# Two graph layers on 2048 nodes: degrees off VectorE, residuals and lone rows off GpSimd, units of four blocks

## The edit

Degrees: ScalarE sums the parts with an activation that accumulates, one row earlier than VectorE did, and GpSimd clamps before its power. Residuals: x of a graph sits in one of three rotating arrays `nodes`, which becomes x1 and then the output in place; VectorE adds both layers straight from PSUM, and the parts of the layer-0 addition also give the sums of the layer norm. Tiles stand in the order `AT` in these arrays, so that the copies need no permuted views. Lone rows: TensorE multiplies `hidden` with the flags, and ScalarE adds the mean as the bias of the copy of `acc1`. Units have four blocks and not eight (40 a graph instead of 24, five buffers instead of three), while the gate product takes a whole block row (16 a graph instead of 24).

```diff
+AT = [8 * (t // 8) + 2 * (t % 4) + t // 4 % 2 for t in range(TILES)]
+TILE_AT = [AT.index(n) for n in range(TILES)]
+
+
+UNIT = 4
+REUSE = TILES // 2
 UNITS = [(r, c, min(c + UNIT, TILES)) for r in range(TILES) for c in range(r, TILES, UNIT)]
 UNITS_OF = [[n for n, (row, _, _) in enumerate(UNITS) if row == r] for r in range(TILES)]
-PAIR_SLOTS = 3
+PAIR_SLOTS = 5
 ADJT_SLOTS = 4
...
+K_IN = {r: [r] if r >= REUSE else [r + 1] if r + 1 < REUSE else [] for r in range(TILES)}
+
...
+            def store_out(b):
+                sp.wait_ge(s_drained, work_base(b + 1) + (W_OUT if b + 1 < BATCH else 0) + 2)
+                sp.dma_start(out[b, :, :], nodes[b % NODE_SLOTS][:, :]).then_inc(s_stored, 16)
...
             def invert_degree(b, r):
 
+                pool.wait_ge(s_degp, TILES * b + r + 1)
+                nc.gpsimd.tensor_scalar(deg[:, r:r + 1], deg[:, r:r + 1], 1e-12, None, ALU.max).then_inc(s_degc, 1)
                 pool.wait_ge(s_degc, TILES * b + r + 1)
-                nc.gpsimd.tensor_tensor(deg_inv[:, r:r + 1], deg[:, r:r + 1], minus_half[:, r:r + 1],
+                nc.gpsimd.tensor_tensor(deg_inv[:, AT[r]:AT[r] + 1], deg[:, r:r + 1], minus_half[:, r:r + 1],
                                         ALU.pow).then_inc(s_deg, 1)
 
...
-            def add_layer0(b):
...
-                nc.gpsimd.tensor_tensor(x1_next, x_norm[:, :], x_in[:, :], ALU.add).then_inc(s_x1, 1)
...
-            def lone(b):
...
-                    d = lone_sum[:, :] if w == CH else hidden[:, 0:w]
-                    nc.gpsimd.tensor_tensor(d, hidden[:, 0:w], hidden[:, w:2 * w],
-                                            ALU.add).then_inc(s_lsm if w == CH else s_lone, 1)
-                    n, w = n + 1, w // 2
-
-            def add_layer1(b, relu_at):
-
-                pool.wait_ge(s_drained, relu_at)
-                res = left[:, AGG_T:AGG_T + ROW]
-                nc.gpsimd.tensor_tensor(res, res, x1[:, :], ALU.add).then_inc(s_out, 1)
-
-            def move_x1(b):
-
-                if b > 0:
-                    pool.wait_ge(s_out, b)
-                nc.gpsimd.tensor_tensor(x1[:, :], x1_next, one[:, 0:1].to_broadcast([P, ROW]),
-                                        ALU.mult).then_inc(s_x1m, 1)
-
             def step(b, l0, more):
...
-            def k_unit(b, n):
...
-                k = k_rows[:, K_AT[r] + at:K_AT[r] + at + w]
-                nc.vector.tensor_tensor_reduce(k, k,
-                                               gate[:, GATE_AT[r] + at:GATE_AT[r] + at + w],
-                                               0.5, 0.0, ALU.mult, ALU.add,
-                                               deg_part[:, col:col + 1]).then_inc(s_k, 1)
-
-            def degree(b, r):
-
-                if r >= 1:
-                    dve.wait_ge(s_drained, work_base(b) + TURN_AT[r] + TURNS[r])
-                dve.wait_ge(s_k, len(UNITS) * b + UNITS_OF[r][-1] + 1)
-                first = 6 * r + (1 if r >= UNIT else 0)
-                nc.vector.tensor_reduce(deg[:, r:r + 1], deg_part[:, first:6 * r + 2 + TURNS[r]], AX_X,
-                                        ALU.add).then_inc(s_degp, 1)
-                dve.wait_ge(s_degp, TILES * b + r + 1)
-                nc.vector.tensor_scalar(deg[:, r:r + 1], deg[:, r:r + 1], 1e-12, None, ALU.max).then_inc(s_degc, 1)
+                w = (TILES - r) * P
+                k = k_rows[:, K_AT[r]:K_AT[r] + w]
+                nc.vector.tensor_tensor_reduce(k, k, gate[:, GATE_AT[r]:GATE_AT[r] + w], 0.5, 0.0, ALU.mult, ALU.add,
+                                               deg_part[:, 5 * r:5 * r + 1]).then_inc(s_k, 1)
 
             def make_k(b, rows):
                 for r in rows:
-                    for n in UNITS_OF[r]:
-                        k_unit(b, n)
-
-            def mean(n, source):
-                nc.vector.tensor_reduce(ln_mean[:, :], tch(source), AX_X, ALU.add).then_inc(s_lsum, 1)
-                dve.wait_ge(s_lsum, n + 1)
+                    k_row(b, r)
+
+            def add_layer0(b):
+
+                x1 = nodes[b % NODE_SLOTS]
+                dve.wait_ge(s_x, 16 * (b + 1))
+                dve.wait_ge(s_deg, TILES * (b + 1))
+                for m in range(2):
+                    dve.wait_ge(s_filled, work_base(b) + W_AGG + m + 1)
+                    for t in range(8):
+                        n = 8 * m + t
+                        x1_made = nc.vector.scalar_tensor_tensor(
+                            x1[:, n * CH:(n + 1) * CH], bank(W_AGG + m)[:, t * CH:(t + 1) * CH], deg_inv[:, n:n + 1],
+                            x1[:, n * CH:(n + 1) * CH], ALU.mult, ALU.add, ln_mean[:, n:n + 1])
+                    x1_made.then_inc(s_drained, 1)
+
+            def mean_x(b):
+
+                dve.wait_ge(s_x, 16 * (b + 1))
+                nc.vector.tensor_reduce(ln_mean[:, :], tch(nodes[b % NODE_SLOTS][:, :]), AX_X, ALU.add).then_inc(s_lsum, 1)
+                dve.wait_ge(s_lsum, b + 1)
+                nc.vector.tensor_scalar(ln_mean[:, :], ln_mean[:, :], 1.0 / CH, None, ALU.mult).then_inc(s_mean, 1)
+
+            def mean_x1(b):
+
+                dve.wait_ge(s_drained, work_base(b) + W_AGG + 2)
                 nc.vector.tensor_scalar(ln_mean[:, :], ln_mean[:, :], 1.0 / CH, None, ALU.mult).then_inc(s_mean, 1)
 
...
+            def add_layer1(b, base):
+
+                res = nodes[b % NODE_SLOTS]
+                for m in range(2):
+                    dve.wait_ge(s_filled, base + m + 1)
+                    r = res[:, m * HALF:(m + 1) * HALF]
+                    nc.vector.scalar_tensor_tensor(r, bank(base + m), 0.0, r, ALU.max, ALU.add).then_inc(s_drained, 1)
...
-                    ended = [r - 2 for r in rows]
                     if j >= 2:
                         invert(b, j - 2)
-                    if rows and ended[0] >= 0:
-                        degree(b + 1, ended[0])
                     logits(b, j)
-                    if rows[1:] and ended[1] >= 0:
-                        degree(b + 1, ended[1])
+                    if j == J_OUT and b > 0:
+                        add_layer1(b - 1, work_base(b) + W_OUT)
+                    if l0 and j == J_X1:
+                        add_layer0(b + 1)
                     if l0 and j == J_CENTER:
-                        dve.wait_ge(s_x1, b + 2)
-                        mean(2 * (b + 1) + 1, x1_next)
+                        mean_x1(b + 1)
                     if j >= 2:
                         masked(b, j - 1, (0, 1))
...
+            def degree(b, r):
+
+                act.wait_ge(s_drained, work_base(b) + TURN_AT[r] + TURNS[r])
+                act.wait_ge(s_k, TILES * b + r + 1)
+                nc.scalar.activation(deg_copy[:, 0:1 + TURNS[r]], deg_part[:, 5 * r:5 * r + 1 + TURNS[r]], ACT.Identity,
+                                     accum_out=deg[:, r:r + 1]).then_inc(s_degp, 1)
...
             def row_end(b, r):
                 if r < TILES:
                     left_row(b, r, REST)
+                if r >= 1 and r - 1 < TILES:
+                    degree(b, r - 1)
...
-                nc.scalar.activation(left[:, AGG_T:AGG_T + ROW], acc0[:, :], ACT.Copy).then_inc(s_agg, 1)
-
-            def to_nodes(dest, n_static, m):
...
-            def agg_back(b):
-                for m in range(2):
-                    act.wait_ge(s_filled, work_base(b) + W_AGG + m + 1)
-                    d, s = to_nodes(x_norm, W_AGG + m, m)
-                    nc.scalar.activation(d, s, ACT.Copy).then_inc(s_drained, 1)
+                nc.scalar.activation(left[:, AGG_T:AGG_T + ROW], acc0[:, :], ACT.Copy,
+                                     scale=cst[:, C_SCALE:C_SCALE + 1]).then_inc(s_agg, 1)
...
-                row = src_row[:, :].rearrange("p (q two n) -> p two q n", two=2, n=P)
                 for k in turns:
                     act.wait_ge(s_filled, work_base(b) + W_SRC + k + 1)
-                    nc.scalar.activation(row[:, k // 2, 4 * (k % 2):4 * (k % 2) + 4, :],
-                                         bank(W_SRC + k).rearrange("p (q n) -> p q n", n=P), ACT.Copy,
+                    at = (2 * (k % 2) + k // 2) * CHUNK
+                    nc.scalar.activation(src_row[:, at:at + CHUNK], bank(W_SRC + k), ACT.Copy,
                                          scale=0.25).then_inc(s_drained, 1)
...
             def acc1_out(b):
-                act.wait_ge(s_acc1, b + 1)
-                nc.scalar.activation(left[:, LEAKY_T:LEAKY_T + ROW], acc1[:, :], ACT.Copy).then_inc(s_hpt, 1)
+                act.wait_ge(s_mm1, TILES * (b + 1))
+                act.wait_ge(s_lmean, b + 1)
+                nc.scalar.activation(left[:, ACC_T:ACC_T + ROW], acc1[:, :], ACT.Identity,
+                                     bias=lone_mean[:, 0:1]).then_inc(s_hpt, 1)
+
+            def lone_out(b):
+                act.wait_ge(s_lone, b + 1)
...
-            def relu_out(base, k):
-                for m in range(2):
-                    act.wait_ge(s_filled, base + k + m + 1)
```

(149 more changed lines are left out.)

70 lines of the change are left out of this document (19 added, 51 removed).

## The computation

```python
def layer0(x, W, U, w_scale):
    Ws = 0.5 * (W + swapaxes(W, -1, -2))
    K = Ws * sigmoid(U @ U.T)[None, :, :]
    deg = maximum(K.sum(axis=-1), 1e-12)
    d = rsqrt(deg)
    K = K * d[:, :, None] * d[:, None, :]
    return w_scale * einsum('bnm,bmc->bnc', K, x)

def layer1(inp, adj, W, a):
    h = einsum('bnf,fo->bno', inp, W)
    lh = leaky_relu(h, 0.2)
    e = (lh @ a[:64, 0])[:, :, None] + (lh @ a[64:, 0])[:, None, :]
    dj = 0.8 * adj + 0.2 * e
    attention = softmax(where(dj > 0, dj, -1e12), axis=1)
    return relu(einsum('bij,bjo->bio', attention, h))

h = maximum(layernorm(x), 0.0)
x = x + layer0(h, adj, U, w_scale)
h = maximum(layernorm(x), 0.0)
x = x + layer1(h, adj, W, a)
```

## The kernel as it stood

| | |
|---|---|
| time, median of 3 runs | 1274.47 us (1273.24 to 1274.99) |
| profiled execution, its own time and span | 1273.1 us, span 1271.3 us |
| busy over the span | DVE 1092.1, PE 882.1, POOL 843.4, ACT 666.1, PEld 375.7 us |
| granted TensorE clock, mean | 0.846 |
| DMA | 286.37 MB, mean 225 GB/s |
| VectorE's waits for ScalarE's copies ahead of the degree sum (L461) | 36.5 us in 27 waits |
| VectorE's mean over the new rows, 128x1024 (L472 of `left`) | 9.7 us in 8 |
| VectorE's waits for exponentials ahead of L499 | 37.5 us |
| GpSimd, L333, L337, L340 (scale and add layer 0) | 14.0, 15.3, 18.8 us |
| GpSimd, L358 and L365 (lone rows) | 18.2 us and 38.0 us |
| GpSimd, L373 and L379 (add layer 1, move rows) | 24.6 and 15.1 us |
| ScalarE's accumulator read, 128x1 (L615) | 198 ns |
| end, on the chain that ended last | L358 at 1255.95 for 1.91 us, then L365 until past 1260 |

### Its profile

One profiled execution on the slowest core, in us unless ns is written; L12 is line 12 of the kernel. 1 busy time (PEld: TensorE's weight loads), 2 busy tenths in 40 slices (PEclk: granted clock), 3 DMA queues, 4 the chain that ended last, 5 costly groups with the idle time before them and its releaser, 6 DMA issues. The chain is left out here.

```text
span 1271.3 us, 13677 instructions
## 1 busy us (share of the span) xinstructions
PE 882.1 (69%) x3888; PEld 375.7 (30%) x3888; DVE 1092.1 (86%) x2386; ACT 666.1 (52%) x1546; POOL 843.4 (66%) x454
## 2 busy tenths in 40 slices
PE   7793579565984668745895658856797458947554
PEld 3351234132331324312341323322242123413111
DVE  4623798999989999899989999899998999896994
ACT  5351348543665447644585436654376435755543
POOL 5958776669767687577766797676876777532002
PEclk9896699787996879867997879968798789979677
DMA  6857457755685656774667566866566656443551
GB/s 221 285 180 293 169 214 266 276 206 225 220 321 223 245 209 225 271 269 179 249 261 282 200 228 215 329 225 236 207 245 264 256 192 238 158 165 132 200 184 47
DMA packets 48635, 286.37 MB, mean 225 GB/s; under 512 B 5408, under 2 KB 7584, under 8 KB 21920
## 3 DMA queue, kind: packets, MB, share of 16 engines
q1 hardware_dynamic: 48560, 285.50, 60.9%
HBM read 281.28 MB, written 4.19 MB: 225 GB/s over the span
## 5 line engine op out<-in xcount | busy, mean ns | idle before, releaser
L699 ACT ACTIVATE exps<-adjt,low 128x512 f32<-128x512 f32 x512 | 332.6, 685 | 170.6 <-DVE adjt L499 170.4
L499 DVE SCALAR_TENSOR_TENSOR adjt<-adjt,dst,exps 128x512 f32<-128x512 f32 x512 | 361.3, 743 | 39.8 <-ACT exps L699 37.5
L311 POOL TENSOR_TENSOR k_rows<-pair 128x1024 f32<-128x1024 f32 (+1 forms) x192 | 373.7, 1956 | 25.2 <-PE work L818 18.9
L914 PE MATMUL acc<-adjt,weighed 128*64 128x512 f32 x1024 | 301.5, 721 | 106.1 <-ACT weighed L710 105.6
L489 DVE CUSTOM_DVE_ANT_0 adjt<-adjt,src_row 128x2048 f32<-128x2048 f32 x128 | 341.4, 2667 | 16.9 <-ACT src_row L679 7.6
L320 POOL TENSOR_TENSOR deg_inv<-deg,minus_half 128x1 f32<-128x1 f32 x128 | 201.5, 1576 | 132.8 <-DVE deg L464 132.6
L450 DVE CUSTOM_DVE_ANT_0 k_rows<-k_rows,gate 128x1024 f32<-128x1024 f32 (+1 forms) x192 | 246.4, 1307 | 29.3 <-POOL k_rows L311 24.7
L839 PE MATMUL acc<-k_rows,scaled 128*64 128x512 f32 (+3 forms) x640 | 189.9, 603 | 56.6 <-ACT scaled L625 56.6
L839 PE MATMUL acc<-left,scaled 128*64 128x512 f32 (+3 forms) x576 | 159.3, 541 | 26.7 <-ACT scaled L625 25.5
L615 ACT ACTIVATE left<-work 128x512 f32<-128x512 f32 (+3 forms) x288 | 147.7, 517 | 40.7 <-PE work L818 40.5
L818 PE MATMUL work<-cst,k_rows 128*128 128x128 f32 x960 | 147.5, 288 | 24.3 <-ACT left L615 10.8
(11 more groups left out here) (63 smaller groups left out, 807.1 us busy)
## 6 DMA issues: line engine op xcount, KB each, us to landing
adjt<-adj_t SPq DMA_DIRECT2D x128, 1024.0 KB, 5.7
pair<-adj_pairs SPq DMA_DIRECT2D x80, 1024.0 KB, 5.6
pair<-adj_pairs SPq DMA_DIRECT2D x16, 896.0 KB, 4.6
pair<-adj_pairs SPq DMA_DIRECT2D x16, 768.0 KB, 6.5
pair<-adj_pairs SPq DMA_DIRECT2D x16, 640.0 KB, 4.0
pair<-adj_pairs SPq DMA_DIRECT2D x16, 512.0 KB, 3.9
pair<-adj_pairs SPq DMA_DIRECT2D x16, 384.0 KB, 3.6
x_in<-x_rows SPq DMA_DIRECT2D x8, 512.0 KB, 6.7
```

The lines of the kernel that those rows point to most:

```text
L311: nc.gpsimd.tensor_tensor(k_rows[:, at:at + w], p[:, 0:w], p[:, w:2 * w], ALU.add).then_inc(s_sum, 1)
L499: nc.vector.scalar_tensor_tensor(a, a, dst[:, j:j + 1], exps[:, (q % 2) * CHUNK:(q % 2 + 1) * CHUNK], ALU.is_lt, ALU.mult, part_sum[:, 4 * ...
L699: nc.scalar.activation(exps[:, (q % 2) * CHUNK:(q % 2 + 1) * CHUNK], adjt[j % ADJT_SLOTS][:, q * CHUNK:(q + 1) * CHUNK], ACT.Exp, bias=low ...
L914: m = pe.matmul(chunk_of(acc1, q), weighed[j % 2][:, :], adjt[j % ADJT_SLOTS][:, q * CHUNK:(q + 1) * CHUNK], start=(j == 0), stop=False)
```

## Measured

The edit cost 1.4% of the run time.

The changed kernel is slower. It took 1292.47 us (median of 4 runs, 1289.41 to 1297.16) against 1274.73 us for the kernel before in the same comparison; the ratio is 1.0144, 95% interval 1.0109 to 1.0179. Its profiled execution took 1294.32 us, with a span of 1292.5 us.

The account below looks back on a forecast made before the run. VectorE was taken to set the pace (busy 139.11 of 150 us mid-span). Savings of 19 us busy, 15 waits, 15 GpSimd hold-ups, 7 end, 6 borders and start make 62; less 14, 1274 - 48 gives 1226 us, between 1195 and 1258.

Parts of the forecast that it names:

- the price of the degree move: 128 degree sums and clamps leave VectorE: some 41 us of work and 15 us of waits saved, about 14 us taken back.
- about 14 us: On ScalarE, the new degree sums stand ahead of exponentials and take back this much of the 62 us gain.
- The case for a slower kernel: Costly ScalarE sums (70 us) and GpSimd clamps delay scaled rows; ScalarE stands still, VectorE waits for exponentials: 1290 us, chance 0.09.
- VectorE's freed work: On VectorE, work dropped less work added: busy time falls by about 19 us.
- GpSimd's lighter load: GpSimd drops 144 us of masked rows, scaling, adding and moving, so it holds VectorE up less: 15 us back.
- one gate product a row: On VectorE, one gate product a row instead of one or two saves about 5 us of fixed cost.
- the dropped chains of GpSimd at the borders: Masked sums and GpSimd's last addition at the end, some 7 us; previous batch's chain and the start, about 6 more.
- The 128 residual pieces: New VectorE additions of 64 columns, about 0.2 us each, 26 us of added work.
- the 16 rectified halves: New VectorE work of 0.66 us each, 11 us added.

## Afterwards

### Why the prediction was wrong

The prediction was 1226 us, 48 us faster, and the kernel became 18 us slower (1274.73 to 1292.47 us).

**The step that failed was the price of the degree move.** The prediction booked VectorE's freed work and waits as gain, 41 and 15 us, and set against it "about 14 us", a figure without a row behind it, for ScalarE's sums ahead of exponentials: a net gain of 42 us. The wait of ScalarE for GpSimd's answer to its own sum was put at nothing in that sum. Measured, the move is a loss. Made alone in the old kernel it took the time from 1274.3 to 1323.56 us, 49 us slower; taken back alone out of the changed kernel it took it from 1292.5 to 1234.43 us, 58 us faster. This is the main cause of the result: without it the change is a gain of 40 us.

**How it costs.** The prediction counted engine work and did not follow the dependency. ScalarE takes its instructions in order. The sum of row r-1 was put at the end of row r, and the scaled row r-1, which needs GpSimd's clamp and power of that sum, comes next in the row work, with at most some exponentials of the other layer or a weighed row between. ScalarE therefore waited at all 128 scaled rows, 249.0 us, against 72 waits and 188.4 us before, and what stood behind it waited too: VectorE's waits for exponentials rose from 37.5 to 117.6 us. Three runs show that it is the trip. With the sum only moved ahead of the copies of its next row, same instructions, the waits were 72 again and the time 1249.5 us, 43 us less. With GpSimd's clamp left out, which shortens each trip, the waits fell by 46 us and the time by 33, to 1259.5 us. With the sum and the clamp on VectorE, the time was 1234.43 us. The last 15 us, from 1249.5 to 1234.43, may be ScalarE's and GpSimd's added work; they were not taken apart. The Trainium skill says in "PSUM — Partial Sum Buffer", section "Engine vs sequencer instructions", that the queues of ScalarE, VectorE and GpSimd are strict first in, first out; this trace agrees: exponentials whose logits were done by 528.0 us began at 529.03, behind a scaled row that had waited 3.03 us.

**The case for a slower kernel was nearly seen.** The prediction's strongest way to the other side had ScalarE standing still in its order and VectorE waiting for exponentials, at 1290 us. The measured time is 1292.47. The path was right, but the near hit of the number is luck, for its prices were not: it booked 70 us of ScalarE's time for the sums and a clamp "like the 1576 ns power". In the changed kernel the sums took 199 ns each with an overlapping read of 195 ns, the clamp took 449 ns in the mean and the power fell from 1576 to 714 ns, so that both together were shorter than the power alone had been. A short trip was enough, since it was waited for 128 times. The chance of 0.09 for a slower kernel was far too low: the order of the degree sum and its scaled row can be read off the diff.

**VectorE's freed work was larger than said.** The prediction counted 19 us less busy time and 15 us from GpSimd's lighter load, 34 in all; VectorE's busy time fell by 102 us. It had given 5 us to one gate product a row. With the four-block units and the whole-row product as the only change to the old kernel, the gate products with their accumulator reads fell from 247.4 to 189.0 us, though GpSimd was busy 52 us more, and the kernel took 11 us less (1274.15 to 1263.35). What GpSimd adds up did not change there, only the lengths of the pieces and of the products. The logits stayed at 339.2 us in that kernel and fell from 341.4 to 322.6 us only in the whole change, in which GpSimd also loses its residual and lone-row work; that is near the 15 us given to the lighter load. That VectorE is held up by GpSimd fits the Trainium skill, "SBUF — State Buffer", section "SBUF: two separate sides", by which a VectorE instruction with two inputs in SBUF and a GpSimd instruction that reads SBUF exclude each other for their whole length. The traces agree in both directions: in the changed kernel a GpSimd clamp that began 0.1 us behind VectorE's 2.29 us logits took 2.26 us instead of 0.22, and in the kernel before a product of 1024 columns that began at 481.15 us took 2.61 us instead of 1.22, while GpSimd was in the middle of an addition until 482.69; the product of 1.22 us, at 470.26, met an idle GpSimd. The addition:

```profile
480.58 2.11 POOL L311 TENSOR_TENSOR k_rows<-pair 128x896 f32<-128x896 f32 x1
```

Why the gate products gained is still not shown. The units and the whole rows were not taken apart, and with both in the old kernel the 8 products of 1024 columns still took 1.84 us in the mean; it was only with the rest of the change that they took 1.22.

**The borders gave less than counted.** The prediction expected some 13 us from the dropped chains of GpSimd at the borders between graphs, the end and the start. Instead the matmuls for the lone rows stood between TensorE's last two gathers, and VectorE waited for the output's transposes in its order, 39.4 us in all. With these matmuls moved ahead of the last but one gather the kernel took 1283.68 us, 9 us less and near the noise, and that wait was 27.4 us. From VectorE's last inverse to the end of the span the changed kernel took 17.1 us (1275.4 to 1292.5) and the one before 16.0 (1255.3 to 1271.3), so the end gained nothing; with the matmuls moved it took 10.3 us.

**Small terms that held.** The 128 residual pieces took 280 ns each plus an overlapping read, 26.8 us busy, where 26 was said; the 16 rectified halves 10.6 us, where 11 was said.

### What to carry to other kernels

Moving a small step off the busiest engine is paid by its place in the new engine's order: if the next instruction there needs an answer that goes out over another engine, the engine stands still for the whole trip, and on every row. Put the producer as early as its inputs allow; here that order alone was worth 43 us with the same instructions. A fall of busy time on the bounding engine proves nothing by itself: look whether its waits rise with it, and test a bundle of changes one by one, since here one part hid a gain of 40 us in the others.

### What the hardware showed that was not expected

The 32 small matmuls for the lone rows are 64 records of 2 columns in the trace. The first 61 of them took 3.5 us at the border of 1183 us and 6.2 us at the very end, 2.8 us more for the same work. The windows of the changed kernel at these two places:

```profile
core 0: us, PE busy (x) PEld busy (x) DVE busy (x) ACT busy (x) POOL busy (x), PEclk, DMA share, GB/s
1182.00:1187.00 5.00, 5.00 (x74) 4.12 (x72) 2.30 (x2) 0.44 (x3) 0.00 (x0) 1.00 0.55 187
1275.00:1282.00 7.00, 7.00 (x68) 6.57 (x67) 0.45 (x5) 0.35 (x2) 0.00 (x0) 0.50 0.00 0
```

The granted clock was 1.00 (2.4 GHz) at the first and 0.50 (1.2 GHz) at the second. Ahead of the second, TensorE had waited 1.9 to 2.6 us before each of the last gathers. These waits do not settle the level by themselves: with the same matmuls moved ahead of the last but one gather, TensorE had waited 2.2, 2.6 and 1.9 us before the last gathers ahead of them, and the 61 records still took 3.5 us in the last graph, from 1261.2 us on:

```profile
1261.00:1265.00 4.00, 4.00 (x68) 3.89 (x68) 3.73 (x12) 3.50 (x7) 0.00 (x0) 0.93 0.00 0
```

So the same small matmuls cost almost twice as much at the lower clock, and a chain that ends the kernel can meet either level. What decided between the two here is not shown.
